# Second-order attention: update product first, U and W between it and its query product, even mixes in the projections' bank

## The diff under test

In the state visit the four sets of 32x32-tile products stood as U (L1734), W (L1737), update (L1743), query (L1746). They now stand as update, U, W, query, with all their waits ahead of the first. Mixes of even tiles go to bank J, those of odd tiles stay in bank X. Bank J's next projection of V waits for the residual of the even mix; the wait ahead of the state products counts odd mixes only. VectorE does the residual of an odd mix ahead of mask_P and low_xT, and that of an even mix where it was.

```diff
@@ -1595,8 +1595,11 @@
         def mixes_at(t):
             return [m for m in (2 * ((t - 7) // 8), 2 * ((t - 10) // 8) + 1) if 0 <= m < NT and t == 8 * (m // 2) + (7, 10)[m % 2]]
 
-        def mixes_to(t):
-            return sum(len(mixes_at(n)) for n in range(t + 1))
+        def mixed(m):
+            return bX if m % 2 else bJ
+
+        def mixes_in_states_to(t):
+            return sum(m % 2 for n in range(t + 1) for m in mixes_at(n))
 
         def halves_to(i):
             return 2 * (i // 2 + 1)
@@ -1702,6 +1705,8 @@
                 def project_V(i):
                     if i % 2 == 0:
                         pe.wait_ge(s_["KT_ready"], halves_to(i))
+                        if i >= 2:
+                            pe.wait_ge(s_["x_ready"], i - 1)
                     else:
                         pe.wait_ge(s_["V_ready"], i)
                     for m, (a, b, c) in enumerate((a, b, c) for a, b in PARTS for c in range(HC)):
@@ -1711,12 +1716,15 @@
 
                 def mix(i, t):
                     pe.wait_ge(s_["O_ready"], UT * (i + 1))
-                    pe.wait_ge(s_["S_ready"], updates_to(min(t - 2, NU - 1)))
-                    pe.wait_ge(s_["O_copied"], min(t - 1, NU))
-                    if i >= 1:
-                        pe.wait_ge(s_["x_ready"], i)
+                    if i % 2:
+                        pe.wait_ge(s_["S_ready"], updates_to(min(t - 2, NU - 1)))
+                        pe.wait_ge(s_["O_copied"], min(t - 1, NU))
+                    elif i + 2 < NT:
+                        pe.wait_ge(s_["KT_ready"], halves_to(i + 2))
+                    else:
+                        pe.wait_ge(s_["V_ready"], NT)
                     for m, (a, b, u) in enumerate((a, b, u) for a, b in PARTS for u in range(UT)):
-                        last = nc.tensor.matmul(bX[:, 0:HID], OT[:, a, (UT * i + u) % (2 * UT)], wo[:, b, u],
+                        last = nc.tensor.matmul(mixed(i)[:, 0:HID], OT[:, a, (UT * i + u) % (2 * UT)], wo[:, b, u],
                                                 start=(m == 0), stop=(m == UT * len(PARTS) - 1))
                     last.then_inc(s_["out_done"], 1)
 
@@ -1727,9 +1735,6 @@
                     return head_rows((h + 1) % HG)
 
                 def state_to_UW(t):
-                    pe.wait_ge(s_["S_ready"], updates_to(t - UT))
-                    pe.wait_ge(s_["QTg_ready"], carrying_tiles_to(tile(t)))
-                    pe.wait_ge(s_["KTg_ready"], carrying_tiles_to(tile(t)))
                     for h in range(HG):
                         nc.tensor.matmul(bU[head_rows(h), 0:P], state_of(t, 0, h), QTg[head_rows(h), tile(t) % 2, t % UT],
                                          start=True, stop=False, tile_position=(h * DK, h * DK))
@@ -1737,11 +1742,12 @@
                         nc.tensor.matmul(bC[turned_rows(h), 0:P], state_of(t, 2, h), KTg[head_rows(h), tile(t) % 2, t % UT],
                                          start=True, stop=False, tile_position=(h * DK, (h + 1) % HG * DK))
 
-                def state_to_O(t):
-                    pe.wait_ge(s_["Ug_ready"], carries_to(t))
+                def updates_to_O(t):
                     for h in range(HG):
                         nc.tensor.matmul(bX[crossed_rows(h), O_AT], state_of(t, 2, h), Ug[head_rows(h), t % 2],
                                          start=True, stop=False, tile_position=(h * DK, (h + 2) % HG * DK))
+
+                def queries_to_O(t):
                     for h in range(HG):
                         nc.tensor.matmul(bX[crossed_rows(h), O_AT], state_of(t, 1, h), QTg[head_rows(h), tile(t) % 2, t % UT],
                                          start=False, stop=False, tile_position=(h * DK, (h + 2) % HG * DK))
@@ -1815,15 +1821,22 @@
                     if t < NU:
                         pe.wait_ge(s_["K_ready"], t + 1)
                         pe.wait_ge(s_["KQe_ready"], t + 1)
-                    if t < NU and carries(t):
-                        state_to_UW(t)
                     if 2 <= t <= NU:
                         pe.wait_ge(s_["O_copied"], t - 1)
                         pe.wait_ge(s_["S_ready"], updates_to(t - 2))
-                        if mixes_to(t) >= 1:
-                            pe.wait_ge(s_["x_ready"], mixes_to(t))
+                        if mixes_in_states_to(t) >= 1:
+                            pe.wait_ge(s_["x_ready"], 2 * mixes_in_states_to(t))
+                    if t < NU and carries(t):
+                        pe.wait_ge(s_["QTg_ready"], carrying_tiles_to(tile(t)))
+                        pe.wait_ge(s_["KTg_ready"], carrying_tiles_to(tile(t)))
                     if 1 <= t <= NU and carries(t - 1):
-                        state_to_O(t - 1)
+                        pe.wait_ge(s_["Ug_ready"], carries_to(t - 1))
+                    if 1 <= t <= NU and carries(t - 1):
+                        updates_to_O(t - 1)
+                    if t < NU and carries(t):
+                        state_to_UW(t)
+                    if 1 <= t <= NU and carries(t - 1):
+                        queries_to_O(t - 1)
                     if t < NU:
                         keys_to_U(t)
                         last = values_to_W(t)
@@ -1972,7 +1985,7 @@
 
                 def residual(i):
                     dve.wait_ge(s_["out_done"], i + 1)
-                    nc.vector.tensor_tensor(R.X[:, i, :], R.X[:, i, :], bX[:, 0:HID], ALU.add).then_inc(s_["x_ready"], 1)
+                    nc.vector.tensor_tensor(R.X[:, i, :], R.X[:, i, :], mixed(i)[:, 0:HID], ALU.add).then_inc(s_["x_ready"], 1)
 
                 def stats(i):
                     dve.wait_ge(s_["x_ready"], i + 1)
@@ -2001,12 +2014,16 @@
                         dve.wait_ge(s_["std_ready"], 2)
                         scales(nc, c, R, REST)
                         nc.vector.memset(R.turnstile[:], 0.0).then_inc(s_["scaled"], 1)
+                    for m in mixes_at(t):
+                        if mixed(m) is bX:
+                            residual(m)
                     if 1 <= t <= NU:
                         mask_P(t - 1)
                     if t % (2 * UT) == 2 and tile(t) + 2 < NT:
                         low_xT(tile(t) // 2 + 1)
                     for m in mixes_at(t):
-                        residual(m)
+                        if mixed(m) is bJ:
+                            residual(m)
                     for m in mixes_at(t - 1):
                         stats(m)
```

## The computation

```python
# H, DK, DV = 16, 32, 32; GAMMA = 0.99; q, k, v = x @ Wq, x @ Wk, x @ Wv
def step(carry, qkv):
    S_K, C_QV, G = carry
    q_t, k_t, v_t = qkv
    C_prev = GAMMA * C_QV
    k_C = jnp.einsum('bhk,bhkv->bhv', k_t, C_prev)
    G = GAMMA * G + k_t[..., :, None] * k_C[..., None, :]
    S_K = GAMMA * S_K + k_t[..., :, None] * k_t[..., None, :]
    C_QV = C_prev + q_t[..., :, None] * v_t[..., None, :]
    S_C = jnp.einsum('bhij,bhjv->bhiv', S_K, C_QV)
    o_t = jnp.einsum('bhk,bhkv->bhv', q_t, S_C - G)
    return ((S_K, C_QV, G), o_t)
# x = x + outs @ Wo
```

## Baseline

| what | value |
|---|---|
| time, median of 3 | 3633.62 us |
| the profiled execution's own time | 3635.29 us |
| its span | 3633.3 us |
| mean granted TensorE clock | 0.97 |
| PE (matmul) busy | 3322.4 us (91%) |
| PEld (weight load) busy | 2924.4 us (80%) |
| DVE (VectorE) busy | 2265.3 us (62%) |
| ACT (ScalarE) busy | 2046.7 us (56%) |
| POOL (GpSimd) busy | 1377.9 us (38%) |
| this attention's products into bank X | 1526.7 to 2823.5 us of the span |
| VectorE's residual (L1975), one | 0.41 us, 64 of them |
| VectorE's mask_P (L1970) and low part of x (L1936), one | 0.68 and 0.69 us in the visit at 2215 us |

### Its profile

How to read it: one execution, slowest core, us unless ns; L and a number is a source line. 1 busy time by engine, 2 the same in 40 slices (tenths; PEclk the granted TensorE clock), 3 DMA queues, 4 the chain that set the end, 5 groups by cost and what they waited for, 6 DMA issues and landing times. The chain is left out here.

```text
span 3633.3 us, 137840 instructions
## 1 busy us (share of the span) xinstructions
PE 3322.4 (91%) x55606; PEld 2924.4 (80%) x55606; DVE 2265.3 (62%) x6633; ACT 2046.7 (56%) x6370; POOL 1377.9 (38%) x2094
## 2 busy tenths in 40 slices
PE   8939999799948999899999999999999999999998
PEld 8929999777737999787888887887887778888877
DVE  6675555688874555555544544444545688888887
ACT  5546565455445565433434443433443689999996
POOL 5755565201024665232323223232322633333225
PEclk9969999999978999999999999999999999999999
DMA  4153342511144443500000000000000133343332
GB/s 128 48 171 81 87 96 55 158 48 54 48 154 118 97 94 64 137 3 3 4 3 4 3 3 3 4 4 3 3 3 4 44 101 115 114 125 107 104 96 98
DMA packets 202924, 235.36 MB, mean 65 GB/s; under 512 B 17968, under 2 KB 182976, under 8 KB 202304
## 3 DMA queue, kind: packets, MB, share of 16 engines
q1 hardware_dynamic: 177728, 192.99, 16.9%
q0 software_dynamic: 24576, 33.57, 5.4%
HBM read 147.46 MB, written 79.04 MB: 62 GB/s over the span
## 5 line engine op out<-in xcount | busy, mean ns | idle before, releaser
L2502 ACT ACTIVATE wa_S<-wa_S,wa_top 128x192 f32<-128x192 f32 x1024 | 463.0, 476 | 36.7 <-DVE wa_top L2598 36.7
L2041 POOL TENSOR_TENSOR so_OT<-so_O,so_OT 128x128 fp32r<-128x128 f32 x256 | 117.6, 459 | 763.4 <-ACT so_OT L1877 763.4
L1956 DVE COPY so_O<-so_bankX 128x128 f32<-128x128 f32 x256 | 74.7, 292 | 507.3 <-PE so_bankX L1769 449.7
L1962 DVE TENSOR_TENSOR so_raw<-so_rows,so_masks 128x1024 f32<-128x1024 f32 x256 | 313.6, 1225 | 109.2 <-PE so_rows L1659 101.4
L2598 DVE CUSTOM_DVE_ANT_0 wa_S<-wa_bank,wa_band 128x192 f32<-128x192 f32 x1024 | 295.1, 349 | 3.4 <-issue 3.4
L1885 ACT ACTIVATE so_KW<-so_bankU 128x128 f32<-128x128 f32 x256 | 71.2, 278 | 326.1 <-PE so_bankU L1666 326.1
L650 POOL DMA_INDIRECT sum_dram<-y,rows x128 | 223.5, 1746 | 29.4 <-issue 26.8
L2390 PE MATMUL wa_bank<-ident,wa_S 128*128 128x128 f32 x1536 | 221.2, 277 | 7.7 <-ACT wa_probT L2509 4.7
L2502 ACT ACTIVATION_READ_ACCUMULATOR wa_S<-wa_S,wa_top 128x1 f32 x1024 | 224.0, 219 | 0.0
L1688 PE MATMUL so_bankJ<-so_xnT,so_w 128*128 128x256 f32 x1500 | 211.8, 291 | 6.7 <-DVE so_xnT L1936 6.6
L728 ACT ACTIVATE m2e_hT<-m_bank,m2e_bias 128x256 fp32r<-128x256 f32 x256 | 126.7, 495 | 154.3 <-PE m_bank L680 148.4
(11 more groups left out here) (456 smaller groups left out, 9758.2 us busy)
## 6 DMA issues: line engine op xcount, KB each, us to landing
m_w_raw<-in_L_ffn_W_dram SPq DMA_DIRECT2D x64, 512.0 KB
wa_V<-wa_V_dram SPq DMA_DIRECT2D x256, 128.0 KB, 2.8
sum_dram<-X SPq DMA_DIRECT2D x16, 1024.0 KB, 4.6
X<-sum_dram SPq DMA_DIRECT2D x16, 1024.0 KB, 7.6
wa_V_dram<-wa_V_new SPq DMA_DIRECT2D x32, 512.0 KB, 3.6
wa_V_rest<-wa_V_dram SPq DMA_DIRECT2D x128, 128.0 KB, 3.1
X<-in_L_attn_a_x_dram SPq DMA_DIRECT2D x8, 1024.0 KB, 11.5
xn_dram<-m2r_xn SPq DMA_DIRECT2D x16, 512.0 KB, 4.5
```

The costliest lines, as they stand in the source:

```text
L1956: nc.vector.tensor_copy(O[:, t % UT], bX[:, O_AT]).then_inc(s_["O_copied"], 1)
L1962: nc.vector.tensor_tensor(AB[:, t % 2].rearrange("p h m t -> p h (m t)"), rows4[:, :, 0:2 * P], masks[:].rearrange("p m t -> p (m t)")[:, ...
L2041: nc.gpsimd.tensor_tensor(OT[:, 1, t % (2 * UT)], O[:, t % UT], OT[:, 0, t % (2 * UT)].bitcast(F32), ALU.subtract).then_inc(s_["O_ready"], 1)
L2502: nc.scalar.activation(S[:, n % 2, z], S[:, n % 2, z], ACT.Exp, bias=top[:, n % 2, z:z + 1], scale=-1.0, accum_out=sums[:, i % 2, SET * c ...
```

## On the chip

The edit saved 2.6% of the run time.

The changed kernel took 3537.3 us (median of 4 runs, 3536.45 to 3541.4), against 3633.65 us before in the same session: ratio 0.9735, 95% interval 0.9718 to 0.9751. The forecast was 3535 us. The span fell by 98.4 us (3633.3 to 3534.9), the mean granted clock stayed at 0.97, and the number of matmuls is the same.

A forecast was written before the change was run, and what follows sets the result against it. In the middle third TensorE sets the pace, with waits for VectorE's residual its main loss. 3633.6 - 56 (residual) - 43 (order of state products) = 3534.6 us; predicted 3535 us, 3512 to 3582 in 8 cases of 10.

The forecast's parts named there:

- TensorE's row of work sets the pace: Middle third of the span: TensorE's matmuls run back to back, so shortening its work or its residual wait moves the end.
- The residual, 56 us: TensorE's waits for VectorE's residual, 61.1 us, shrink to about 5 us through the bank and order changes: 56 us gained.
- 0.15 us: Wait for the residual left in each of 32 odd-mix visits, 5 us in all.
- The waits ahead of the first product priced at nothing: State visit: new waits ahead of U and W are for work done a microsecond or more earlier, so cost nothing.
- The pairing, 43 us: State visit: update pairs with U, W with query, 0.48 instead of 0.68 us; 0.20 us saved in 216 visits.
- The way to slower, broken pairing and more changes of tile (3649 us): State visit: U-W pairing lost (0.20 us), another tile change (0.13 us), 71 us over 216 visits; slower given 0.04.
- The 0.13 us: State visit: extra time from query set to keys product, taken as the cost of a change of tile.

## Review

### Why the time came out as forecast, and where the reasoning failed

The kernel went from 3633.65 to 3537.3 us; 3535 us had been forecast, with 56 us from the residual and 43 us from the state products. Both parts are there, but the cause given for the second was wrong, and both were off by some 9 us, one down and one up. That they cancel is luck.

**TensorE's row of work sets the pace: held.** What was taken out of it came back as time. The waits for the residual fell by 46.5 us (61.1 to 14.6 us), where 56 had been forecast, and 216 visits times 0.24 us of state products are 52 us, where 43 had been forecast. That these 98 us equal the span's fall of 98.4 us is luck too: the waits ahead of the scores grew by 11.7 us (6.4 to 18.1 us), so that some 11 us of the gain stand in no row named here.

**The residual, 56 us: held, one size off.** With the mixes and residuals as changed and the state visit as before, the kernel took 3576.2 us against 3631.0 us, 54.8 us less; the state visit as changed brings it from there to 3537.3 us, 39 us more. The even mix's wait is gone. What is left for the odd mix ahead of the update product is 12.7 us in 24 visits, 0.53 us each, where 0.15 us had been put.

**The waits ahead of the first product priced at nothing: missed for odd mixes.** They are for work long done, and behind the larger job they are indeed free. But some now stand behind the wait for the residual, which is a real one, and are handled only once that is over. With the two for the scaled queries and keys moved behind the update product, the 12.7 us became 7.1 us, 0.23 us a visit. And U and W, which before had run while TensorE waited for the residual, now stand behind that wait: with U and W ahead of it again, 0.3 us of the 12.7 us was left.

**The pairing, 43 us: the step that failed.** It said that a set is overlapped only when its neighbour in the program lies on another 32x32 tile, so that U and W between update and query make two pairs of 0.24 us each. The trace shows three sets at once and the query set alone. The 0.24 us read for U and W in the kernel before were mostly the waits behind them: without these the update starts 0.06 us after U. With U and W put first again, but all waits ahead, three sets ran together as well: 0.63 us from the first set to the keys product, where 0.81 us had been before and 0.57 us is the changed kernel's, and the kernel took 3540.1 us. With update and query next to each other it was 0.57 us, and 3535.0 us. The order is worth 0.06 us a visit at most.

**The main cause in the state visit is where the waits stand.** Before, U and W came first, and then four waits stood between them and the update product. In visits without a mix all were for work long done: in the one of the kernel before whose first set starts at 2224.90 us, VectorE had written the last of it, the new state, by 2222.67 us. The profile gave that stretch no wait at all. Yet they kept the update out of the three-set group: 0.81 us from first set to keys product with four waits behind U and W (3576.2 us), 0.69 us with two (3556.7 us), 0.63 us with none (3540.1 us). The change gathered them ahead of the first product, where in visits without an odd mix they cost nothing: the first set starts when the larger job of some 1.6 us ends, and no wait is recorded. The number of waits alone does not explain it: with four waits between update and U, behind four products of heads instead of eight, the sets took 0.57 us and the kernel 3527.1 us.

The Trainium skill, in "TensorE: Matmul & The Clock Gate", section "Part 3: Packing small matmuls — row/col tiling", describes a reorder window in which later weight loads that do not conflict are pulled ahead of running matmuls, so that tiles overlap, while "MATMULs are pc-monotone in start AND end". On the overlap of tiles this case's trace agrees (three sets start 0.03 us apart). On the order it differs: with the query products ahead of U and W in the program, U and W are recorded 0.19 and 0.16 us before them. Here the records are followed; that the array itself took them in this order is not shown otherwise.

**The way to slower, broken pairing and more changes of tile (3649 us): did not come.** No run showed a cost for going from one 32x32 tile to another. The 0.13 us was seen only where it had been before, from the query set to the keys product (0.33 to 0.35 us, against 0.22 us from update to query in the kernel before).

**Open.** Why TensorE waits ahead of a visit's scores is not explained: 18.1 us in 22 places in the changed kernel, 13.9 us with the state visit as before, 6.4 us in the kernel before. The profile names nothing that it waits for.

### What to carry to other kernels

A wait for something long done can still cost TensorE time, and the profile lists no wait for it; to find it, compare the distance of starts between sets. Here such waits were free ahead of the first of a group of small products, behind a long job. So gather them there, put those that really can be late last, so that no others are handled after them, and consider leaving work that does not need the late result ahead of them. And when a change moves both the order and the waits, undo each alone before the order gets the credit.

### What the runs showed of the hardware

- Three sets of 32x32-tile products on different tiles took 0.24 us until the fourth set started, hardly more than the 0.22 us from the update set to the query set that follows it on the same tiles in the kernel before. The 0.24 us that U and W seemed to take there were the waits behind them: without these the update started 0.06 us after U.
- The order in the program of such sets hardly mattered (0.57, 0.57 and 0.63 us for three orders); a set whose tile was busy was recorded after sets on free tiles that stood behind it.
- Waits already satisfied, behind eight products of heads, made the sets longer by 0.06 us for two and 0.18 us for four; behind four products, two or four of them cost nothing.
- Where TensorE had just waited for the residual, two fewer satisfied waits ahead of the next product saved 0.23 us, and four between two sets put the second 0.2 us later.
